# Two transformer layers on one core: the order of the steps taken from a planner's clock for each engine, instead of merged by fixed cost totals

**Profile.** How to read it: one execution, slowest core, us unless ns; L and a number is a source line. 1 busy time by engine, 2 the same in 40 slices (tenths; PEclk the granted TensorE clock), 3 DMA queues, 4 the chain that set the end, 5 groups by cost and what they waited for, 6 DMA issues and landing times. The chain is left out here.

```text
span 3076.7 us, 42665 instructions
## 1 busy us (share of the span) xinstructions
PE 2433.1 (79%) x15968; PEld 1416.3 (46%) x16030; DVE 1929.6 (63%) x4585; ACT 1444.1 (47%) x3177; POOL 734.1 (24%) x1088
## 2 busy tenths in 40 slices
PE   4898879878789777688779877887888688978767
PEld 2444435435455333344345544544555355645445
DVE  2655566586465787555865578657655675667567
ACT  2465434334433343233545666645655465655411
POOL 0010012000012002220024332443434344435322
PEclk8999889988899897889989879888998799989889
DMA  6243321102402102311211211121121221110000
GB/s 172 58 114 90 88 76 45 34 25 49 125 21 44 44 12 68 84 27 24 65 36 33 54 44 40 24 70 24 30 48 43 58 44 32 39 51 8 26 29 14
DMA packets 95373, 154.71 MB, mean 50 GB/s; under 512 B 12062, under 2 KB 79782, under 8 KB 88542
## 3 DMA queue, kind: packets, MB, share of 16 engines
q1 hardware_dynamic: 87358, 120.85, 17.0%
q0 software_dynamic: 7808, 31.13, 3.2%
HBM read 102.92 MB, written 49.02 MB: 49 GB/s over the span
## 5 line engine op out<-in xcount | busy, mean ns | idle before, releaser
L1504 ACT ACTIVATE prob<-bank 128x512 f32<-128x512 f32 (+3 forms) x768 | 345.2, 496 | 424.7 <-PE bank L1156 225.8
L1782 DVE TENSOR_REDUCE row_max<-bank 128x1 f32<-128x512 f32 (+3 forms) x768 | 381.6, 550 | 254.4 <-PE bank L1142 214.6
L1530 ACT ACTIVATE prob<-prob 128x512 f32<-128x512 f32 (+3 forms) x768 | 367.4, 522 | 122.0 <-DVE prob L1822 119.9
L1139 PE MATMUL bank<-SK,SQ 102*128 102x512 bf16 (+3 forms) x768 | 247.5, 361 | 100.5 <-DMA SK<-const_ones_rows 35.6
L1822 DVE TENSOR_SCALAR prob<-bank 128x512 int32<-128x512 int32 (+3 forms) x384 | 200.1, 550 | 174.1 <-PE bank L1217 174.0
L2055 POOL TENSOR_TENSOR prob<-prob,Y 128x128 f32<-128x128 f32 x512 | 236.0, 484 | 278.3 <-ACT prob L1530 276.5
L1156 PE MATMUL bank<-SQ,SK 105*128 105x512 bf16 (+3 forms) x768 | 249.9, 358 | 52.7 <-DVE row_max L1782 20.8
L1217 PE MATMUL bank<-SQ,SK 96*128 96x512 bf16 (+3 forms) x768 | 210.4, 355 | 99.1 <-DVE prob L1822 68.2
L1304 PE MATMUL bank<-arena 128*128 128x385 f32 (+2 forms) x640 | 258.7, 532 | 32.1 <-DMA arena<-VO_dram 17.7
L1326 PE MATMUL bank<-arena 128*128 128x256 f32 (+1 forms) x960 | 231.9, 396 | 2.7 <-DVE arena L1857 1.4
L1525 ACT ACTIVATE prob<-bank 128x512 f32<-128x512 f32 (+3 forms) x384 | 187.0, 487 | 68.8 <-PE bank L1217 67.7
(11 more groups left out here) (226 smaller groups left out, 4744.5 us busy)
## 6 DMA issues: line engine op xcount, KB each, us to landing
qk_dram<-qk_parts SPq DMA_DIRECT2D x128, 192.0 KB, 2.8
SQ<-qk_dram SPq DMA_DIRECT2D x32, 384.0 KB
SK<-qk_dram SPq DMA_DIRECT2D x32, 384.0 KB
SQ<-qk_dram SPq DMA_DIRECT2D x32, 256.0 KB
SK<-qk_dram SPq DMA_DIRECT2D x32, 256.0 KB
A_dram<-arena SPq DMA_DIRECT2D x48, 154.0 KB
VO_dram<-arena SPq DMA_DIRECT2D x48, 154.0 KB
arena<-fp_gu_dram POOLq DMA_DIRECT2D x4, 1408.0 KB, 7.0
```

Source lines behind the costliest of these rows:

```text
L1139: mm = e.matmul(bank[:, 0:s.width], mem.SQ[s.i][0:MAX_ROW, s.h, s.t * P:(s.t + 1) * P], mem.SK[s.i][0:MAX_ROW, s.h, s.k0:s.k0 + s.width], ...
L1504: e.activation(prob[s.slot][:, 0:s.width], banks[s.bank][:, 0:s.width], ACT.Exp).then_inc(S["exps"], 1)
L1530: e.activation(p, p, ACT.Square, bias=EPS_POW / 2, scale=0.5).then_inc(S["squares"], 1)
L1782: e.reduce_max(mem.row_max[:, s.h, s.t, s.half:s.half + 1], banks[s.bank][:, 0:s.width], AX.X).then_inc(S["row_max"], 1)
```

**Starting point.**

- time, median of 3 runs: 3075.89 us (3070.33 to 3084.51)
- profiled execution: time / span: 3077.95 / 3076.7 us
- TensorE matmul (PE) busy: 2433.1 us, 79% of the span
- VectorE (DVE) busy: 1929.6 us, 63%
- ScalarE (ACT) busy: 1444.1 us, 47%
- GpSimd (POOL) busy: 734.1 us, 24%
- mean granted TensorE clock: 0.892 of full speed

**Computes.**

```python
x = x + _L0_attn_ref(_layernorm(x), ...)    # 16 heads of 16, ALiBi, causal softmax
x = x + _L0_xattn_ref(_layernorm(x), ctx)   # 16 heads of 64 over 77 context tokens
x = x + _L0_ffn_ref(_layernorm(x), ...)     # ternary weights, 8-bit activations, inner 1024, silu(gate)*up
x = x + _L1_attn_ref(_layernorm(x), W)      # causal, |q.k|^2 with learned decays in place of the softmax
x = x + _L1_xattn_ref(_layernorm(x), ctx)   # 8 heads of 64
x = x + _L1_ffn_ref(_layernorm(x), ...)     # FP4 blocks of 16 for weights and activations, inner 704
```

**Modification.** Each step now gets an end time on a planned clock of its engine, from a table of costs. `merged`, `pipelined` and the declared totals go. The work is split into many small generators (projections, loads, maxima, exponentials, weighing, the parts of the second attention, every tile of a cross-attention or feed-forward by itself); each tells what its next step needs, and `run` always continues the one whose next step could start first on the planned clocks, plus a fixed lateness for some kinds. Rings hand out the slot that is free first by plan. Cross-attention and feed-forward still follow one another through one shared arena, batch by batch; the folding of the second layer's cross weights comes after the first layer's feed-forward of batch 1 (before: batch 0), the FP4 weights after batch 2 (before: batch 1). The instructions of the steps stay the same, with waits added in three of them. The reads of a group's rows may now be overwritten after its last scores, not after its last weighing.

```diff
-def merged(*streams):
-    live = []
-    for generator, total, begin, end in streams:
...
-def pipelined(tiles, stages):
...
+PE_F32, PE_BF16, PE_TURN = 0.84, 0.42, 109
+ACT_BASE, ACT_COL, DVE_BASE, DVE_COL, POOL_BASE, POOL_COL = 190, 0.82, 150, 1.05, 120, 2.8
+DRAIN, SIGNAL, DMA_ISSUE, DMA_LANDS = 200, 60, 70, 2600
...
+COST = dict(
+    xn_turned=lambda s: 4 * PE_TURN, qk_projected=lambda s: 2 * HALF * PE_F32, v_projected=lambda s: 4 * C * PE_F32,
...
+    scores=lambda s: s.width * PE_BF16 + 56 * s.diag, weighed=lambda s: s.width * PE_F32 + 30,
...
+AHEAD = 900
+class Need:
+    def __init__(self, engine, then=None, steps=(), rings=(), after=0.0):
+        self.engine, self.then, self.steps, self.rings, self.after = engine, then, steps, rings, after
...
     def add(self, kind, engine, **f):
         s = Step(kind, engine, **f)
         self.steps.append(s)
+        links = [s.src, s.src2, s.src3, s.over, s.over2, s.bank_after, *s.free]
...
+        begin = max([self.busy[engine]] + [x.end for x in links if x])
+        if kind in COST and kind not in LOADS:
+            cost = COST[kind](s)
+            self.busy[engine] = begin + cost
+            s.end = begin + cost + SIGNAL + (DRAIN if engine == "tensor" else 0)
+        else:
+            self.busy[engine] = begin + DMA_ISSUE * s.inc // 16
+            s.end = self.busy[engine] + LOADS.get(kind.rstrip("0123"), DMA_LANDS)
         return s
...
+    def when(self, need):
+        t = self.busy[need.engine]
+        if need.then:
+            t = max(t, self.busy[need.then] - AHEAD)
...
+        for ring in need.rings:
+            if len(ring.idle) < need.rings.count(ring):
+                return None
+            t = max(t, ring.when())
+        return t + need.after
+    def run(self):
+        while self.streams:
+            first, at = None, None
+            for stream in self.streams:
+                t = self.when(stream[1])
+                if t is not None and (at is None or t < at):
+                    first, at = stream, t
...
+    def others(self):
+        yield from self.cross_weights(0)
+        yield from self.ternary_weights()
+        for l in range(2):
+            for b in range(BATCH):
+                yield from self.cross_attention(l, b)
+                yield from (self.bitlinear_ffn(b) if l == 0 else self.fp4_ffn(b))
+                if (l, b) == (0, 1):
+                    yield from self.cross_weights(1)
+                if (l, b) == (0, 2):
+                    yield from self.fp4_weights()
     def everything(self):
...
+        for generator in (self.projections(), self.loads(), self.maxima(), self.exponentials(), self.weighing(), self.powers(),
+                          self.squaring(), self.diagonals(), self.decaying(), self.decaying_values(), self.weighing_powers(),
+                          self.others()):
+            self.stream(generator)
+        self.run()
...
+FRONT_LATE, MAXIMA_LATE, SCORES_LATE, WEIGHTS_LATE = 0.0, 300.0, 200.0, 0.0
```

More of the change, by code:

```diff
@@ L90 @@
     inc: int = 1
+    end: float = 0.0
     n: int = 0
@@ L128, in __init__, with when @@
         self.idle, self.freed_by = list(range(n)), [None] * n
+    def when(self):
+        return min(self.freed_by[i].end if self.freed_by[i] else 0.0 for i in self.idle)
     def take(self):
-        at = self.idle.pop(0)
+        at = min(self.idle, key=lambda i: self.freed_by[i].end if self.freed_by[i] else 0.0)
+        self.idle.remove(at)
         return at, self.freed_by[at]
@@ L187, in __init__ @@
         self.mem = mem
-        self.steps = []
+        self.steps, self.known, self.streams = [], {}, []
+        self.busy = {e: 12000.0 for e in ("tensor", "vector", "scalar", "gpsimd", "sync")}
         self.banks = Ring(RING)
@@ L219, in number, with stream @@
             at[s.engine] = s.at = at.get(s.engine, 0) + 1
+    def stream(self, generator):
+        need = next(generator, None)
+        if need:
+            self.streams.append([generator, need])
+    def when(self, need):
+        t = self.busy[need.engine]
+        if need.then:
+            t = max(t, self.busy[need.then] - AHEAD)
+        for s in need.steps:
+            if isinstance(s, str):
+                s = self.known.get(s)
+                if s is None:
+                    return None
+            if s:
+                t = max(t, s.end)
+        for ring in need.rings:
+            if len(ring.idle) < need.rings.count(ring):
+                return None
+            t = max(t, ring.when())
+        return t + need.after
@@ new lines, in run @@
+    def run(self):
[5 more added lines that the diff above has]
+                    first, at = stream, t
+            assert first, [(s[0].__name__, [x for x in s[1].steps if isinstance(x, str) and x not in self.known]) for s in self.streams]
+            need = next(first[0], None)
+            if need:
+                first[1] = need
+            else:
+                self.streams.remove(first)
@@ L238, in attention_front @@
             if t < NT:
-                slot, over = self.xn["a"].take()
-                ahead.append(self.normed(b, "a", t, 2, slot, stats, over))
+                yield Need("vector", steps=(stats,), rings=(self.xn["a"],), after=late)
+                ahead.append(self.normed(b, "a", t, 2, stats))
                 if t == 0:
@@ L334, in row_maxima @@
                     diag = half == t // TPB
[L335 to L338, removed]
-                                  over=self.max_parts_free)
-                    self.banks.release(bank, rm)
@@ new lines, in weighing @@
+    def weighing(self):
+        for n in range(BATCH * NG):
+            b, g = n // NG, n % NG
+            for half in range(2):
+                for kt in range((half + 1) * TPB):
+                    yield Need("tensor", steps=("probs%d,%d,%d" % (n, half, kt), "v0,%d" % b, self.out_bank_free[half]))
+                    width, probs = self.sets[n, half, kt]
+                    mm = self.add("weighed", "tensor", g=g, half=half, kt=kt, width=width, many=tuple(probs),
+                                  last=kt == (half + 1) * TPB - 1, src=self.known["v0,%d" % b], over=self.out_bank_free[half])
+                    for p in probs:
+                        self.probs.release(p.slot, mm)
+                yield Need("scalar", steps=(mm,), rings=(self.outs,))
+                slot, over = self.outs.take()
+                cp = self.add("out_copied", "scalar", half=half, slot=slot, src=mm, over=over)
+                self.out_bank_free[half] = cp
+                self.stream(self.group_out(n, half, cp))
+            if g == NG - 1:
+                self.known["weighed%d" % b] = mm
@@ new lines, in out_projection, with powers @@
+        self.xnT_free = mm
+        self.known["attended0,%d" % b] = self.x_by[b]
+    def powers(self):
+        for step in range(BATCH * NG):
+            n, i = BATCH * NG + step, step % 2
+            for half in range(2):
+                for kt in self.key_tiles(half):
+                    q0 = max(half * HALF, kt * P)
+                    width = (half + 1) * HALF - q0
+                    for h in range(HG):
+                        by = "vector" if h % 2 else "scalar"
+                        yield Need("tensor", by, ("operands%d" % n, "used%d" % (BATCH * NG - 1)), (self.banks, self.probs), after=SCORES_LATE)
+                        mm = self.in_bank("pow_scores", i=i, h=h, kt=kt, q0=q0, width=width, many=self.operands[n])
+                        slot, over = self.probs.take()
+                        ab = self.out_of_bank("abs_dve" if h % 2 else "abs_act", by, h=h, slot=slot, width=width, src=mm, over=over)
+                        self.known["abs%d,%d,%d,%d" % (step, half, kt, h)] = ab
+            self.known["used%d" % n] = mm
@@ new lines, in key_tiles, with squaring @@
+    def key_tiles(self, half):
+        return range((half + 1) * TPB)
+    def squaring(self):
+        for step in range(BATCH * NG):
+            for half in range(2):
+                for kt in self.key_tiles(half):
+                    for h in range(HG):
+                        at = "%d,%d,%d,%d" % (step, half, kt, h)
+                        yield Need("scalar", steps=("abs" + at,))
+                        ab = self.known["abs" + at]
+                        self.known["square" + at] = self.add("squares", "scalar", h=h, slot=ab.slot, width=ab.width, src=ab)
@@ new lines, in diagonals @@
+    def diagonals(self):
+        for step in range(BATCH * NG):
+            for half in range(2):
+                for n in range(TPB):
+                    for h in range(HG):
+                        at = "%d,%d,%d,%d" % (step, half, half * TPB + n, h)
+                        decay = "decay%d,%d,%d" % (step, half, h)
+                        yield Need("gpsimd", steps=("square" + at, decay))
+                        sq = self.known["square" + at]
+                        dg = self.add("diag_powers", "gpsimd", h=h, slot=sq.slot, kt=n, src=sq, src2=self.known[decay])
```

(119 more changed lines are left out.)

855 lines of the change are left out of this document (364 added, 491 removed).

**After the run.** Slower: a run takes 1.9% more time than it did.

The changed kernel takes 3137.7 us (median of 4 runs, 3125.7 to 3141.0), the kernel before 3078.1 us (4 runs beside it, 3070.3 to 3084.5): a ratio of 1.0188, 95% interval 1.0151 to 1.0224.

The account below looks back on a forecast made before the run. TensorE was taken to bound the kernel, by order rather than load. Unchanged ends of 277 us plus a middle of 2637 us, or about 2520 at a better clock, gave 2800 to 2914; 2840 us was chosen, 8 in 10 between 2640 and 3080.

Parts of the forecast that it names:

- At 86%, between the two stretches: Middle of the kernel: TensorE's share rises from 81% to 86%, so its 2268 us of work take 2637 us, not 2800.
- The clock comes to 0.93: Middle of the kernel: granted clock rises from 0.89 to 0.93, taking the 2637 us to about 2520.
- The last 177 us, with one batch left: End of the kernel: one batch's cross-attention and feed-forward, bound by VectorE and GpSimd chains, left unchanged in the forecast.
- The opening 100 us and the last 177 us: Both ends of the kernel: 277 us taken as unchanged, said to hold about 165 us of TensorE work.
- upper sum: Whole kernel: 2914 us, the upper end of the forecast's sum of 2800 to 2914 us.
- This should harm the order less than it looks: Planned costs: projections planned at 0.86 us but taking 1.96 should do little harm, as other engines wait for TensorE.
- The opposite case that the forecast named: Whole kernel: TensorE planned too fast, attention runs ahead, several batches end alone at 67%; about 3180 us; slower had chance 0.18.
- waits in the middle: Middle of the kernel: part of TensorE's many short waits for other engines, within 643.6 us of idleness, should go.

**Why the prediction was wrong.**

Forecast were 2840 us and a faster kernel; measured were 3137.7 us, slower by 1.9%. The cause has two parts that overlap, and either one mended alone undoes the whole loss. One is the planner's new order of the FP4 feed-forward's tiles, which lets TensorE run dry in a stage that now stands alone three times at the end: with only that tile order put back to the old one the kernel took 3055.8 us, 81.9 us less and 0.75% below the kernel before. The other is the planner's price of float32 matmuls, half of the true one: with true prices alone the kernel took 3041.3 us, 96.4 us less. With both mended it took 3000.9 us, 136.8 us less and 2.5% below the kernel before; so 41.5 us are common to the two. In the feed-forward that is seen directly: it takes 134 us alone, 121 with true prices, 110 in the old order.

- **"At 86%, between the two stretches": the step that failed by most.** The forecast let TensorE's share in the mixed stretch rise from 81% to 86%, halfway to the best 100 us of the old trace (90%). It rose from 79.6% (of the first 2897 us) to 82.5% (of the first 2500 us). The 90% did come, for 900 us: from 300 to 1200 us TensorE was busy 810.9 us, before 716.0. It did not last: from there to 2500 us it was busy 78.6%, before (to 2897 us) 80.4%, and after that 67%. The first layer's attention was over at 1186 us, before at 1570; so the early density fits work taken from what later stretches needed to mix with, which no run isolates. In none of the eight orders of the same steps that were measured (before, after and six experiments) was TensorE busy more than 81% of the whole span. The forecast had no row for a lasting 86%, only two windows and a value between them.
- **"The clock comes to 0.93": it did not.** The mean granted clock was 0.887, before 0.892. It did follow density, 0.94 from 300 to 1200 us, 0.87 from there to 2500 and 0.83 in the last 624 us, so the thinner end took back what the denser beginning gave. The idle time that was to shrink did not: 643.1 us, before 643.6 by the trace (some 632 with the 62 matmul records that the trace of before lacks, an estimate). The same work kept TensorE busy for 2481.3 us instead of 2433.1 (some 2445 with them); each of the three FP4 feed-forwards at the end kept it busy 7 to 8 us longer than the one that stood alone before, at a clock of 0.77 to 0.80 for 0.87.
- **The last 177 us, with one batch left, were taken over as they were: wrong twice.** Three batches stand there instead of one, and each is slower: 135, 133 and 134 us for the FP4 feed-forward instead of 110. Three times 24 us is 72 us, nearly all of the 81.9 us that putting the tile order back returned. One placement matters most among those tried: the rounding of a tile's input on VectorE. In the old order it sits between the halves of another tile's gates; in the new one it stands among the roundings of hidden values, and TensorE waits for the input 17.0 us longer in the last feed-forward. In the old tile order, with only this rounding moved so, the time rose from 3055.8 to 3109.8 us; but there TensorE waited for the hidden values (25.5 us in the last feed-forward for 14.5) and not for the input. So the move shows that the place of this rounding is worth 54 us, and not that the changed kernel loses them by the same path.
- **A smaller slip in the sum.** The opening 100 us and the last 177 us were said to hold about 165 us of TensorE; the trace has 52.5 and 126.0, 178.5 us together. By the forecast's own working its upper sum falls by 15 us, to 2899, further from what was measured.
- **"This should harm the order less than it looks": wrong by 96 us.** The rows of before had shown the price to be half (1.96 us for a projection planned at 0.86 us), and the forecast argued it away: as all other engines then wait for TensorE, little is lost. With true prices alone the time fell by 96.4 us. What the wrong price does to the order is seen in part: the chain of cross-attention and feed-forward lags, as the first batch left its first feed-forward (last addition to X) at 921 us instead of 745, and with true prices at 795. That it lags because the planner sees TensorE free too early and gives the banks to attention is argued, not shown. The true price stands in TensorE's timeline of the kernel with the old tile order (start, us, engine, line, operation, records; four records are two matmuls of 352 columns): 2991.12 to 2992.30, 1.18 us for 704 columns, 1.68 ns per column, where the plan had 0.84.

```profile
2991.12 1.35 PE L1537 MATMUL bank<-arena 128*128 128x352 f32 x4
2992.30 1.35 PE L1528 MATMUL bank<-arena 128*128 128x352 f32 x4
```

  The Trainium skill, "FP8 and Floating Point Precision", section "TensorE Precision Notes", says that true float32 makes four passes through the array; if a pass takes a cycle of 2.4 GHz per column, four would take 1.67 ns, an estimate from that page, and the trace agrees with 1.68.
- **The opposite case that the forecast named saw the place, and its cause is only half shown.** It foresaw that a plan with TensorE too fast lets attention run ahead and leaves several batches alone at 67%, and 3180 us; attention did end at 2539 us (before 2894), TensorE's share of the last 624 us was 67%, and the price was part of the cause. But when attention was held back to the old distance, one batch alone at the end, the kernel took 3174.1 us, 36 us more: the mixed stretch fell from 82.5% to 79.1%. And the fastest kernel measured, at 3000.9 us, still ended its attention 460 us before the end. So running ahead need not lose, where the tiles that are left are well ordered; whether holding it back would help such a kernel was not tried.
- **What held:** the change removes no work, and waits in the middle did go: scores waiting for VectorE, 68.2 us before, are down to 5.7 us or less for each releaser. They came back as other waits: 149.5 us for GpSimd's quantised FP4 values (51.4 before), 51.7 us for a weighing that needs its output bank copied.

The change's other part, folding the second layer's weights one feed-forward later, is no part of the loss: with it undone alone the kernel took 3198.0 us, 60 us more. How it gains that much stays open.

**What to carry to other kernels.**

A list scheduler is as good as its prices: check each against the start-to-start time of the same instruction in a trace before believing its order, above all on the engine that bounds the kernel. A greedy choice of the step that can start first knows nothing of the step after it; where a stage will run alone, compare its own time in both kernels first (here 110 and 134 us), since a hand-made order of stages can be kept for that stage inside the planner. And do not take a level between two windows of a trace as one that a better order will hold: this one held 90% for 900 us and 78.6% for the next 1300.

**What the runs showed of the hardware.**

One VectorE instruction of the FP4 tiles became slower where its place changed. The second step of the input's rounding (128x256, float32) took 294 ns on average in the kernel before and 721 ns in the last feed-forward of the changed one; groups of VectorE's instructions by shape in those two stretches, before and after (busy us, mean ns, idle before):

```profile
L1975 DVE TENSOR_SCALAR arena<-arena 128x256 f32<-128x256 f32 x8 | 2.4, 294 | 0.3
```
```profile
L2100 DVE TENSOR_SCALAR arena<-arena 128x256 f32<-128x256 f32 x8 | 5.8, 721 | 0.3
```

Three of the eight took 1.43 us, and each of them lies over an operation of GpSimd on 704 columns, as here in the timeline of the changed kernel; the other five, with no such operation beside them, took 0.29 us:

```profile
3019.31 1.39 POOL L2233 TENSOR_TENSOR arena<-arena 128x704 f32<-128x704 f32 x1 [0.58 <-DVE arena L2092]
3019.41 1.43 DVE L2100 TENSOR_SCALAR arena<-arena 128x256 f32<-128x256 f32 x1
```

VectorE's instruction ends 0.14 us after GpSimd's. In the old order the first step of the same rounding was the one that fell on GpSimd: it took 0.64 us in five of eight tiles and 0.29 in the others, 506 ns on average, now 268. So both orders pay, the new one more: 5.8 + 2.1 us for the two steps of eight tiles, before 2.4 + 4.0. An order decides not only who waits for whom but also which instructions of two engines fall on each other; the planner has a fixed price for each. The Trainium skill, "GPSIMD Engine Reference", section "1. Specifications", says that GpSimd's interfaces to SBUF are shared with VectorE, with contention for some of VectorE's instructions; the trace agrees for these two steps. The third step of the rounding, which started when GpSimd's operation was over, took its usual 0.42 us.

TensorE's clock fell where the new order left it dry: the four records of a pair of matmuls (L1517) took 2.66 us after a stretch with 4.93 and 2.41 us of idleness, and 1.35 us a few microseconds later (at 3055.27): twice the time, the lower and the upper of its two levels, 1.2 and 2.4 GHz. The granted clock was 0.54 of full speed from 3040 to 3051.1 us and 1.00 from 3053 to 3062. TensorE's timeline of the changed kernel there, and the two windows:

```profile
3043.50 1.54 PE L1536 MATMUL bank<-ident,arena 128*128 128x128 f32 x6 [4.93 <-POOL arena L2241]
3047.45 0.69 PE L1509 MATMUL bank<-ident,arena 128*128 128x128 f32 x2 [2.41 <-POOL arena L2241]
3048.61 2.66 PE L1517 MATMUL bank<-arena 128*128 128x352 f32 x4 [0.47 <-ACT arena L1762]
...
3055.27 1.35 PE L1517 MATMUL bank<-arena 128*128 128x352 f32 x4
```
```profile
3040.00:3051.10 11.10, 4.72 (x12) 2.89 (x13) 9.29 (x14) 1.30 (x4) 4.99 (x4) 0.54 0.00 0
3053.00:3062.00 9.00, 8.24 (x34) 5.32 (x33) 4.19 (x11) 1.35 (x4) 0.62 (x1) 1.00 0.00 0
```
